# Last stage of a fused block: other engines and another order for adding up gathered expert results

## The diff under test

Four buffers replace three. Pairs 3, 4 and 5 of the shared experts stand ahead of all sums in every engine's program; pairs 6 and 7 are woven around sums 0 and 1. VectorE adds rows 3 to 5 onto rows 0 to 2 in one instruction, then row 2 into `base`, row 1 onto row 0, and row 0 into `base`. TensorE sums the patch rows and `base` by seven products with the identity into PSUM; ScalarE copies the sum to `base` and the output is stored from there. GpSimd has nothing to do in the stage.

```diff
--- before.py
+++ after.py
@@ -44,6 +44,7 @@
 LAST_EARLIER = {3: (0, 3), 4: (5, 8), 5: (8, 12), 6: (14, 18), 0: (10, 13), 1: (15, 18)}
 LAST_FRONT = {4: (3, 5), 6: (12, 14), 1: (13, 15)}
 EARLY = 3
+AHEAD = 3
 T2 = 2 * NP_
 PT = 2 * L
 TOKENS = B * L
@@ -1854,28 +1855,20 @@
 
 def combine(nc, lsb, sem, arena, banks, out, v):
 
-    base, results = v["base"], v["results"]
-    RING = 3
-    total = part(arena, 0, RING, 3, D)
-    got = arena[:, 3840:3840 + RING * 3 * KE * D].rearrange("p (u t k d) -> p u t k d", u=RING, t=3, k=KE)
+    ident, base, results = v["ident"], v["base"], v["results"]
+    RING = 4
+    got = arena[:, 0:RING * 3 * KE * D].rearrange("p (u t k d) -> p u t k d", u=RING, t=3, k=KE)
+    at = RING * 3 * KE * D
     shared = Shared(v, "_late", EARLY, sem, dict(
-        act_g=part(arena, 1536, NS, PT), hT=part(arena, 1536 + NS * PT, NS, PT), b_g=banks[0:2], b_u=banks[2:4],
+        act_g=part(arena, at, NS, PT), hT=part(arena, at + NS * PT, NS, PT), b_g=banks[0:2], b_u=banks[2:4],
         b_y=banks[4][:, 0:3 * D].rearrange("p (t d) -> p t d", t=3)))
+    b_p = banks[5:7]
     loaded = [sem(f"loaded{u}") for u in range(RING)]
-    sum_ready = sem("sum_ready5")
+    sums = sem("sums")
     total_ready = sem("total_ready")
-    patch_sums = sem("patch_sums")
+    patch_done = sem("patch_done")
     patch_ready = sem("patch_ready")
-    out_done = [sem(f"out_done{u}") for u in range(RING)]
-
-    def store(act, n):
-        u = n % RING
-        act.wait_ge(total_ready, n + 1)
-        act.wait_ge(patch_ready, n + 1)
-        for w in range(2):
-            b = 2 * n + w
-            act.dma_start(out[b, NP_:L, :], total[:, u, w, :]).then_inc(out_done[u], 16)
-            act.dma_start(out[b, 0:NP_, :], total[w * NP_:(w + 1) * NP_, u, 2, :]).then_inc(out_done[u], 16)
+    out_done = sem("out_done")
 
     def sync(sp):
         for j in range(SB):
@@ -1883,8 +1876,8 @@
         for n in range(PAIRS):
             u = n % RING
             if n >= RING:
-                sp.wait_ge(sum_ready, n - RING + 1)
-                sp.wait_ge(patch_sums, 3 * (n - RING + 1))
+                sp.wait_ge(total_ready, n - RING + 1)
+                sp.wait_ge(patch_done, n - RING + 1)
             at = KE * 3 * P * n
             sp.dma_start(got[:, u, 0:2, :, :], results[at:at + 2 * P * KE, :].rearrange("(t p k) d -> p t (k d)", t=2, k=KE)
                          .rearrange("p t (k d) -> p t k d", k=KE)).then_inc(loaded[u], 16)
@@ -1892,55 +1885,65 @@
             sp.dma_start(got[0:T2, u, 2, :, :], results[at:at + T2 * KE, :].rearrange("(p k) d -> p k d", k=KE)).then_inc(loaded[u], 16)
 
     def tensor(pe):
-        for n in range(EARLY, PAIRS):
+        def patches(n):
+            u = n % RING
+            pe.wait_ge(loaded[u], 16 * 2 * (n // RING + 1))
+            if n >= 2:
+                pe.wait_ge(patch_ready, n - 1)
+            if n >= EARLY:
+                pe.wait_ge(shared.added, 2 * (n - EARLY + 1))
+            o, one = b_p[n % 2][0:T2, 0:D], ident[0:T2, 0:T2]
+            for k in range(KE):
+                pe.matmul(o, one, got[0:T2, u, 2, k, :], start=(k == 0), stop=False)
+            pe.matmul(o, one, base[0:T2, 3 * n + 2, :], start=False, stop=True).then_inc(patch_done, 1)
+
+        for n in range(EARLY, EARLY + AHEAD):
             shared.products(pe, n)
+        for n in range(PAIRS):
+            patches(n)
+            if EARLY + AHEAD + n < PAIRS:
+                shared.products(pe, EARLY + AHEAD + n)
 
     def scalar(act):
+        for n in range(EARLY, EARLY + AHEAD):
+            shared.silu(act, n)
         for n in range(PAIRS):
-            if EARLY + n < PAIRS:
-                shared.silu(act, EARLY + n)
-            if n > 0:
-                store(act, n - 1)
-        store(act, PAIRS - 1)
-        for u in range(RING):
-            act.wait_ge(out_done[u], 16 * 4 * len(range(u, PAIRS, RING)))
+            act.wait_ge(patch_done, n + 1)
+            act.activation(base[0:T2, 3 * n + 2, :], b_p[n % 2][0:T2, 0:D], ACT.Copy).then_inc(patch_ready, 1)
+            if EARLY + AHEAD + n < PAIRS:
+                shared.silu(act, EARLY + AHEAD + n)
+            act.wait_ge(patch_ready, n + 1)
+            for w in range(2):
+                act.dma_start(out[2 * n + w, 0:NP_, :], base[w * NP_:(w + 1) * NP_, 3 * n + 2, :]).then_inc(out_done, 16)
+            act.wait_ge(total_ready, n + 1)
+            for w in range(2):
+                act.dma_start(out[2 * n + w, NP_:L, :], base[:, 3 * n + w, :]).then_inc(out_done, 16)
+        act.wait_ge(out_done, 16 * 4 * PAIRS)
 
     def gpsimd(po):
-
+        pass
+
+    def vector(ve):
+        for n in range(EARLY, EARLY + AHEAD):
+            shared.hidden(ve, n)
+            shared.add(ve, n)
         for n in range(PAIRS):
             u = n % RING
-            g, o = got[0:T2, u, 2, :, :], total[0:T2, u, 2, :]
-            po.wait_ge(loaded[u], 16 * 2 * (n // RING + 1))
-            po.tensor_tensor(g[:, 0:3, :], g[:, 0:3, :], g[:, 3:6, :], ALU.add).then_inc(patch_sums, 1)
-            po.wait_ge(patch_sums, 3 * n + 1)
-            if n >= RING:
-                po.wait_ge(out_done[u], 16 * 4 * (n // RING))
-            po.tensor_tensor(o, g[:, 0, :], g[:, 1, :], ALU.add).then_inc(patch_sums, 1)
-            po.wait_ge(patch_sums, 3 * n + 2)
-            po.tensor_tensor(o, o, g[:, 2, :], ALU.add).then_inc(patch_sums, 1)
-            po.wait_ge(patch_sums, 3 * n + 3)
-            if EARLY <= n:
-                po.wait_ge(shared.added, 2 * (n - EARLY + 1))
-            po.tensor_tensor(o, o, base[0:T2, 3 * n + 2, :], ALU.add).then_inc(patch_ready, 1)
-
-    def vector(ve):
-
-        for n in range(PAIRS):
-            u = n % RING
-            if EARLY + n < PAIRS:
-                shared.hidden(ve, EARLY + n)
-            if n >= RING:
-                ve.wait_ge(out_done[u], 16 * 4 * (n // RING))
+            late = EARLY + AHEAD + n < PAIRS
+            g, o = got[:, u, 0:2, :, :], base[:, 3 * n:3 * n + 2, :]
             ve.wait_ge(loaded[u], 16 * 2 * (n // RING + 1))
-            ve.tensor_reduce(total[:, u, 0:2, :], got[:, u, 0:2, :, :].rearrange("p t k d -> p t d k"), AX.X,
-                             ALU.add).then_inc(sum_ready, 1)
+            ve.tensor_tensor(g[:, :, 0:3, :], g[:, :, 0:3, :], g[:, :, 3:6, :], ALU.add).then_inc(sums, 1)
+            if late:
+                shared.hidden(ve, EARLY + AHEAD + n)
             if n >= EARLY:
                 ve.wait_ge(shared.added, 2 * (n - EARLY + 1))
-            ve.wait_ge(sum_ready, n + 1)
-            ve.tensor_tensor(total[:, u, 0:2, :], total[:, u, 0:2, :], base[:, 3 * n:3 * n + 2, :],
-                             ALU.add).then_inc(total_ready, 1)
-            if EARLY + n < PAIRS:
-                shared.add(ve, EARLY + n)
+            ve.wait_ge(sums, 3 * n + 1)
+            ve.tensor_tensor(o, o, g[:, :, 2, :], ALU.add).then_inc(sums, 1)
+            ve.tensor_tensor(g[:, :, 0, :], g[:, :, 0, :], g[:, :, 1, :], ALU.add).then_inc(sums, 1)
+            ve.wait_ge(sums, 3 * n + 3)
+            ve.tensor_tensor(o, o, g[:, :, 0, :], ALU.add).then_inc(total_ready, 1)
+            if late:
+                shared.add(ve, EARLY + AHEAD + n)
 
     return sync, gpsimd, tensor, scalar, vector
```

## The program it belongs to

```python
B, S, d = hidden_states.shape            # 16, 164, 128
x = hidden_states.reshape(-1, d)
shared = jnp.zeros_like(x)
for e in range(NS):                      # NS = 2
    shared = shared + _swiglu_ffn(x, sWg[e], sWu[e], sWd[e])
...
top_w, top_i = jax.lax.top_k(probs, K)   # K = 6 of 64 experts
...
routed = jnp.zeros_like(x)
for e in range(E):
    routed = routed + _swiglu_ffn(x, Wg[e], Wu[e], Wd[e]) * gate[:, e:e + 1]
out = (shared + routed + x).reshape(B, S, d)
```

## Baseline

| what | value |
|---|---|
| median of three runs | 772.36 us (770.42 to 773.49) |
| the profiled execution | 774.15 us |
| its span in the trace | 772.3 us |
| TensorE busy | 486.0 us (63%) |
| VectorE busy | 593.1 us (77%) |
| ScalarE busy | 440.9 us (57%) |
| GpSimd busy | 510.8 us (66%) |

### Profiler output for the unedited kernel

How to read it: one execution, slowest core, us unless ns; L and a number is a source line. 1 busy time by engine, 2 the same in 40 slices (tenths; PEclk the granted TensorE clock), 3 DMA queues, 4 the chain that set the end, 5 groups by cost and what they waited for, 6 DMA issues and landing times.

```text
span 772.3 us, 16654 instructions
## 1 busy us (share of the span) xinstructions
PE 486.0 (63%) x3100; PEld 395.7 (51%) x3101; DVE 593.1 (77%) x3055; ACT 440.9 (57%) x1464; POOL 510.8 (66%) x644
## 2 busy tenths in 40 slices
PE   4865657648556574675645565777778868777270
PEld 3543546535445453454433344767667757766150
DVE  3899999999999999999995163757667666656187
ACT  2468987777778877777666321545445455545010
POOL 3325344786887868878686773667777777777453
PEclk9988986876578877788775567989989999999776
DMA  8950091010110101101011633345444444443474
GB/s 278 193 89 2 2 382 68 22 46 16 46 35 20 40 18 36 40 16 38 29 42 42 241 105 90 104 118 143 123 133 136 133 123 132 132 127 92 140 231 147
DMA packets 57946, 76.25 MB, mean 99 GB/s; under 512 B 10705, under 2 KB 48146, under 8 KB 57010
## 3 DMA queue, kind: packets, MB, share of 16 engines
q1 hardware_dynamic: 42162, 49.31, 22.9%
q0 software_dynamic: 12096, 24.37, 9.4%
q10 hardware_dynamic: 3648, 2.14, 0.9%
HBM read 43.76 MB, written 32.01 MB: 98 GB/s over the span
## 4 chain that ended last, share of the span: by engine, by line
POOL 23%; issue 19%; PE 14%; DMA 5%; DVE 5%; ACTq 5%; ACT 4%; SPq 1%; DVEq 1%; POOLq 1%
POOL dispatch L1373 12%; ACTq L1640 4%; POOL arena L1010 3%; POOL results L1668 3%; DMA arena<-dispatch 2%; PE b_x L1693 2%; POOL w_d L987 2%; PE b_pt L1703 2%; DVE arena L1935 2%; PE b_scores L1693 2%; DMA results<-arena,dest 2%; ACT arena L1744 2%; PE b_scores L545 1%; DVEq L1640 1%; SPq L1657 1%
## 5 line engine op out<-in xcount | busy, mean ns | idle before, releaser
L1668 POOL DMA_INDIRECT results<-arena,dest x186 | 179.6, 965 | 72.8 <-issue 49.3
L1373 POOL DMA_INDIRECT dispatch<-rec,rows_i x126 | 123.4, 979 | 37.4 <-issue 35.8
L555 PE MATMUL b_pt<-mats,arena 128*82 128x128 f32 x168 | 57.0, 356 | 135.7 <-POOL arena L1010 135.7
L555 PEld LDWEIGHTS b_pt<-mats,arena 128*82 128x82 f32 x168 | 25.3, 151 | 158.9 <-issue 154.1
L1120 DVE MATCH_REPLACE8 arena<-arena 128x164 f32<-128x164 f32 x336 | 101.5, 310 | 0.0
L1010 POOL TENSOR_TENSOR arena<-arena 128x492 f32<-128x492 f32 x56 | 68.9, 1231 | 45.2 <-ACT arena L838 44.5
L1797 DVE SCALAR_TENSOR_TENSOR arena<-arena,before 128x64 f32<-128x64 f32 x186 | 40.6, 227 | 68.7 <-issue 44.3
L1744 ACT ACTIVATE arena<-b_pt,arena 128x128 f32<-128x128 f32 x124 | 38.9, 364 | 87.2 <-PE b_scores L1703 40.8
L1111 DVE MAX8 arena<-arena 128x8 f32<-128x164 f32 x336 | 87.1, 312 | 0.0
L847 ACT ACTIVATE w_d<-b_pt 82x768 f32<-82x768 f32 x56 | 44.8, 800 | 60.6 <-PE b_pt L556 60.6
L1693 PE MATMUL b_scores<-arena 128*128 128x128 f32 x496 | 69.2, 284 | 13.9 <-DVE arena L1781 12.0
(11 more groups left out here) (292 smaller groups left out, 1370.5 us busy)
## 6 DMA issues: line engine op xcount, KB each, us to landing
arena<-dispatch SPq DMA_DIRECT2D x186, 96.5 KB
w_gu<-in_w_gu SPq DMA_DIRECT2D x6, 1408.0 KB, 14.3
dispatch<-zeros SPq DMA_DIRECT2D x1, 6176.0 KB, 34.8
arena<-results SPq DMA_DIRECT2D x8, 768.0 KB
w_d<-in_w_d SPq DMA_DIRECT2D x5, 704.0 KB, 7.7
results<-arena,dest POOLq DMA_INDIRECT x186
dispatch<-rec,rows_i POOLq DMA_INDIRECT x126, 2.4
arena<-results SPq DMA_DIRECT2D x8, 216.0 KB
```

The lines of the kernel that those rows point to most:

```text
L555: pe.transpose(b_pt[0:HK, 0, t, :], pr[:, 0:HK], ident[:, :])
L1373: po.indirect_dma_start(self.dispatch, bass.IndirectOffsetOnAxis(rows[0:m, t, k:k + 1], 0), rec[0:m, t, :], None).then_inc(sent, 16)
L1668: po.indirect_dma_start(results, bass.IndirectOffsetOnAxis(dest[:, j, t:t + 1], 0), y[:, j, t, :], None).then_inc(stored[j], 16)
```

## Timing with the edit

About level: a run takes 0.42% less time than it did.

The changed kernel took 768.5 us (median of 20 runs, 761.31 to 771.73) against 770.88 us before (20 runs, 768.06 to 774.99): ratio 0.9958, interval 0.9942 to 0.9973. It is faster, by 2.4 us between the medians; I had forecast 9. The time itself lies at the upper edge of the range I gave, the gain at a quarter of the forecast. The gain is 0.4%, so what came out is "within 0.5%", to which I had given 0.07.

What follows compares the result with a forecast made beforehand. The prediction took VectorE to set the last stage's pace once the first gathered results landed: 731.9 + 12.6 + 6 x 2.4 = 758.9 us for the last total, then some 4 us to the end; 763.4 us, range 759 to 769.

Steps and rivals of the forecast that it cites:

- the six pairs behind them: Last stage, the pairs after the first two: VectorE takes 6 x 2.4 us up to the last total.
- Cheaper sums: VectorE in the last stage: one 768-element addition (0.98 us) and three of 256 (0.43 us each), 2.3 to 2.4 us a pair.
- Three pairs ahead of the loads: Shared pairs 3, 4 and 5, about 2 us of VectorE each, move ahead of 731.90 into waiting time.
- Pairs 0 and 1: Start of last stage: VectorE waits for patch sums, gates, SiLU and hidden product; about 6 us each at full clock.
- the slower alternative: TensorE at its lower clock when pair 0 arrives: sums 0 and 1 take 18 us together, end 767 to 768.
- The loads fit: Loads in the last stage: 9.2 MB at 320 GB/s end near 756 us.
- The end: After the last total at 758.9 us only two text stores follow; the end comes some 4 us later, about 763.

## Afterwards

### Why the prediction was wrong: the direction held, the size did not

**The main cause.** The forecast had the last stage 9.3 us shorter, and it was 5.4 us shorter in the first pair of traces (4.8 in the mean of two each). The missing 4 us can be placed by the terms of the forecast's sum: 3.0 us lie in the first two pairs, which took 15.6 us from the first sum to their second total instead of 12.6; 0.4 us in the six pairs behind them (14.8 instead of 14.4); and 0.6 us in the end. In the first two pairs VectorE waits for the shared experts of pairs 6 and 7, which stand behind TensorE's patch sums and began at TensorE's lower clock. The buffers wait with it: load 4 was issued 14.9 us and load 5 21.4 us after load 0, each as a total was done, with the DMA engines at shares of 0.15 and 0.08 in between. Behind that VectorE ran six pairs almost without a wait (0.40 us for loads). With those two shared pairs left out, load 5 went out after 14.0 us, the hole was gone, the stage took 37.5 us instead of 40.8 and 41.6, and the kernel 764.34 us against 771.4 before.

Neither VectorE's wait nor the late buffers is the price alone. With gates put ahead of the patch sums, VectorE finished total 0 in 2.9 us instead of 9.1, but the buffers then waited for the patch sums, load 5 went out at 20.8 us, VectorE waited 2.95 us in all for loads 5 to 7, and the stage stayed at 40.7 us. With the patch rows added by GpSimd, load 5 went out at 15.2 us, but VectorE's additions were slower and the stage took 40.0 us. Over the five traces of kernels that keep the shared pairs 6 and 7 in the stage and the patch rows on TensorE, load 5 was issued 20.8 to 22.4 us after load 0, and the stage ended 19.2 to 20.3 us behind that issue every time.

**Where the gain came from.** Before the change load 5 was issued just as late, at 20.9 and 20.7 us, and the stage ended 25.3 and 25.1 us behind it; after the change it ended 19.4 and 19.2 us behind it. So the whole gain lies behind load 5, and nothing was won in front of it. How it divides among the new sums, the shared pairs 4 and 5 that moved out of the way and the fourth buffer is not shown: no run puts one of them back alone.

**Cheaper sums: right.** I took 2.3 to 2.4 us a pair for one addition of 768 elements and three of 256, instead of 3.26. They took 0.95 and 0.42 us, and undisturbed pairs followed one another at 2.19 us. The price of an added element was partly luck: the rows that I named (256 elements in 0.48 us, 328 in 0.49) do not give 1.1 ns; measured it is (0.95 - 0.42) us over 512 elements, 1.04 ns.

**A condition of it that I did not see.** This price was measured with GpSimd idle, and beside GpSimd's additions it is higher. With the patch rows added by GpSimd, as before the change, the same additions took 1.16, 0.90, 0.64 and 0.54 us on average and pairs followed at 3.44 us; the buffers came back 6.2 us sooner (load 5), and still the stage took 40.0 us. In the last pair of that run, once GpSimd was done, the three short additions took 0.42 us each again. The old reduction, with its one input, didn't mind: before the change it took 2.77 us at 731.90 with GpSimd adding beside it, and 2.81 us at 749.14 with GpSimd idle. The Trainium skill, in "SBUF — State Buffer", section "Who interferes with whom", states that a VectorE instruction with two SBUF inputs contends with a GpSimd instruction that reads SBUF, and that `tensor_reduce` never contends on trn2. By that rule the new sums need GpSimd quiet and the old one did not, and the traces agree on both. Moving the patch rows off GpSimd was therefore part of what made the sums cheap, and its price was paid on TensorE. On balance it gained nothing that these runs can show: the kernel took 766.74 us with the patch rows on GpSimd, and 768.5 and 769.65 us with them on TensorE.

**Three pairs ahead of the loads: right.** The shared additions of pair 5 began 3.7 us before the first load landed.

**Pairs 0 and 1: the step that failed.** I took "about 6 us for each of the first two pairs at full clock", 12.6 us in all. They took 15.6 and 15.1 us in the two traces. The mechanism was right, and so was the size at full clock: pair 1, at full clock, took 6.5 us, and with 30 idle products that kept the clock up both pairs took 15.2 us, 2.7 of them because patch sum 0 waited for those products to end. The clock in pair 0 was the mistake; that pair took 9.1 and 8.6 us. TensorE idled 3.7 us or more for the first load and its clock fell to 1.2 GHz (granted 0.77 in the window before the first patch sum, then 0.50), so patch sum 0 took 3.3 us instead of the 1.7 us of a later one, and the gates some 3.9 us instead of 2.4, 3.1 us more together. I had both pairs at the lower clock as the slower alternative, at 18 us; only pair 0 was, as the clock was back at 2.4 GHz (granted 1.00) before pair 1.

**"The loads fit": failed, but cost little by itself.** I divided 9.2 MB by 320 GB/s and had the loads end 30 us after the first issue. The eight loads move 8.06 MB; only with the stores' 1.35 MB does it come near 9.2. Above all, such a division holds only if a buffer is always free. The last load landed 33.9 us after the first issue. VectorE waited 0.40 us for it, since its own sums were nearly as late, so this step hid a second limit rather than making the error.

**The end.** I had it some 4 us behind the last total; it was 4.6 us. TensorE's last patch sum, at the lower clock, ended 1 us after that total, but it is not shown to be the reason: the end came 4.7 us behind the last total before the change, and 4.9 us with the patch rows added by GpSimd.

**From the stage to the kernel: half is not located.** Of the 9 us forecast, 1.5 come from the baseline: I reckoned from the median of three runs, 772.36 us, and that of 20 is 770.88. The stage is 4.8 us shorter (46.2 and 45.8 us before, 40.8 and 41.6 after), and the medians moved by 2.4 and 1.8 us. The stage began at 726.1 and 722.8 us in two traces of the same kernel before, and at 722.0 to 726.2 us in the seven of changed kernels, and the first scatter to `dispatch` (the write of the first token records for the experts), some 580 us earlier, already began at 141.2 and 140.0 us before and at 140.1 to 144.3 after. From there to the stage the two traces of the kernel before need 584.9 and 582.8 us and the seven of changed kernels 581.9 to 583.4, so nothing is lost there. Most of the spread arises in the first 145 us, in code that the change does not touch. Whether the missing 2.4 and 3.0 us are a systematic shift there or chance is open; nine traces with such a spread can't tell, and no run was made for it.

### What to carry to other kernels

Before trusting "bytes by bandwidth" for a ring of buffers, write down for every load which instruction frees its buffer and when, and beside it what the summing engine does until then: here four orders of TensorE's work that all issued load 5 some 21 to 22 us after load 0 all left the stage at 40.7 to 41.6 us. If something optional (shared work, patch sums) stands between a landed buffer and its release, put it before the first load lands or behind the release on every engine, since mending one engine's order moved the wait to the next. And when a VectorE reduction with one input is replaced by additions with two, check what GpSimd does at that time.

### What the hardware showed that I had not expected

- VectorE's additions of 256 elements took 0.42 us with GpSimd idle and up to 1.11 us with GpSimd adding beside them; GpSimd's addition of 384 elements took up to 1.86 us instead of the 1.00 it took beside the old reduction.
- TensorE's clock did not come back in the kernel without pairs 6 and 7: it was at 0.50 in every window from 730 to 761 us, though TensorE was busy 1.8 to 2.0 us of every 2 from 732 to 756 us, with products on 72 x 72 weights alone. In both traces of the changed kernel it rose to 1.00 towards the end of the gates of pair 6 (128 x 128 weights, 328 columns) and fell again between 753 and 756 us, in a stretch of patch sums broken by waits for loads.
- With 16 idle products put on TensorE while it waited for the first load, the engine idled only 1.5 us ahead of patch sum 0, and the clock still fell, at about 731.3 us, 1.5 us after its work began again. With 30 such products it did not idle there, and the clock stayed at 1.00 until 750 us.
- The first of four loads landed 5.7 to 7.3 us after its issue, in traces of the same kernel too (5.7 and 7.3), so a first landing read from one trace can be 1.6 us off in the next.
